# The skip term of a state space layer: from a diagonal matmul on TensorE to a ScalarE write into PSUM

## The diff under test

ScalarE now writes `u * D` into y's bank by two activations (Copy with a scale for each partition), at units 2, 10, 19 and 26 of its program (18 in place of 19 in the last step), ahead of that unit's decays, as soon as `y_ready` says that the bank was read. TensorE waits for that write (`y_begun`) and adds all states with `start=False`. The diagonal matrix, its build on GpSimd and its matmuls are gone. The wait for the end of attention moves from TensorE to ScalarE.

```diff
--- before.py
+++ after.py
@@ -672,12 +672,12 @@
                 values(batches - 1, tiles - 1)
                 sum_over_keys(batches - 1)
 
-            def attention_done(eng):
-                eng.wait_ge(attn_ready, (batches + 1) * chunks)
-
-            return values_last, attention_done
-
-        return run_sync, run_gpsimd, run_scalar, run_vector, run_tensor
+            return values_last
+
+        def attention_done(eng):
+            eng.wait_ge(attn_ready, (batches + 1) * chunks)
+
+        return run_sync, run_gpsimd, run_scalar, run_vector, run_tensor, attention_done
 
 
 def mamba(nc, x, attn_dram, wo_t, w_in_t, conv_w, conv_b, w_x_t, w_dt_t, dt_b, a_log, d_skip,
@@ -712,6 +712,7 @@
     ACT_ROUND, ACT_LOG0, ACT_GATE = (24, 30), 27, 4
     ACT_FIRST_Z = (0, 1, 2)
     DVE_SUM, DVE_X1, DVE_CONV = 5, (2, 4), (11, 12, 13, 15)
+    Y_BEGIN, Y_BEGIN_LAST = (2, 10, 19, 26), (2, 10, 18, 26)
     LATE_GROUPS = 3
     POOL_C, POOL_C_LAST = (10, 11, 12, 16, 19), (9, 12, 26, 28)
     C_BEHIND = 2
@@ -760,7 +761,6 @@
         mix = sb("b_mix", [P, group, width])
         norm_sb = sb("b_norm", [P, width])
         spare = sb("b_spare", [P, group * width])
-        d_diag = sb("b_d_diag", [P, inner_chunks, P])
         w_out = sb("b_w_out", [P, inner_chunks, width])
         gate = (gate_even, sb("b_gate_odd", [P, inner_chunks, T]))
 
@@ -773,7 +773,7 @@
         decay = psum("b_decay", [P, 2, SG * 2 * T])
 
         ready = sem("b_ready")
-        a_ready, diag_ready = sem("b_a_ready"), sem("b_diag_ready")
+        a_ready, y_begun = sem("b_a_ready"), sem("b_y_begun")
         wo_loaded, loaded, out_loaded = sem("b_wo_loaded"), sem("b_loaded"), sem("b_out_loaded")
         x_half_loaded, z_half_loaded = sem("b_x_half_loaded"), sem("b_z_half_loaded")
         attn_loaded, x_loaded = sem("b_attn_loaded"), sem("b_x_loaded")
@@ -991,11 +991,6 @@
 
             def front(j, par):
                 norm_rstd(j)
-                pool.wait_ge(loaded, LOADED)
-                pool.wait_ge(x_product, 1)
-                pool.tensor_tensor(d_diag[:], ident[:].unsqueeze(1).to_broadcast([P, inner_chunks, P]),
-                                   d_sb[:].unsqueeze(2).to_broadcast([P, inner_chunks, P]),
-                                   ALU.mult).then_inc(diag_ready, 1)
 
             def body(i, par, first, last):
                 j = i + 1
@@ -1036,7 +1031,7 @@
             run_steps(pool, front, body, lambda: None)
             return lambda: weigh_out(steps - 1)
 
-        def run_scalar(act, in_last_step):
+        def run_scalar(act, in_last_step, attention_done):
             act.wait_ge(ready, 7)
 
             def take_squares(t):
@@ -1126,6 +1121,14 @@
 
                 act.wait_ge(low_ready, j * 2 + h + 1)
                 act.activation(e_round[h], e_round[h], ACT.Ln, bias=1.0).then_inc(log_ready, 1)
+
+            def begin_sums(i, par, p):
+
+                act.wait_ge(y_ready, i * pairs + p + 1)
+                for cc in range(2):
+                    c = 2 * p + cc
+                    ins = act.activation(y_ps[:, cc * T:(cc + 1) * T], u[:, par, c, :], ACT.Copy, scale=d_sb[:, c:c + 1])
+                ins.then_inc(y_begun, 1)
 
             def front(j, par):
                 layernorm(j, par)
@@ -1151,6 +1154,10 @@
                 j = i + 1
                 for m in range(units):
                     p, g = m // groups, m % groups
+                    if m in (Y_BEGIN_LAST if last else Y_BEGIN):
+                        if first and m == Y_BEGIN[0]:
+                            attention_done(act)
+                        begin_sums(i, par, p)
                     if not first or m >= 2:
                         k, n = (i, m - 2) if m >= 2 else (i - 1, units + m - 2)
                         if n in on_pool(k):
@@ -1325,7 +1332,7 @@
             run_steps(dve, front, body, lambda: end_pair(steps - 1, 1, pairs - 1))
             return lambda: add_input(steps - 1, 1, True)
 
-        def run_tensor(pe, values_last, attention_done):
+        def run_tensor(pe, values_last):
             pe.sem_inc(summed, 4)
             pe.wait_ge(ready, 7)
             pe.wait_ge(wo_loaded, WO_LOADED)
@@ -1425,20 +1432,13 @@
                 for n in range(1, pairs):
                     for cc in range(2):
                         project_in_z(j, n, cc)
-                pe.wait_ge(diag_ready, 1)
-                attention_done(pe)
 
             def body(i, par, first, last):
                 j = i + 1
                 for m in range(units):
                     p, g = m // groups, m % groups
                     if g == 0:
-
-                        pe.wait_ge(y_ready, i * pairs + p + 1)
-                        for cc in range(2):
-                            c = 2 * p + cc
-                            pe.matmul(y_ps[:, cc * T:(cc + 1) * T], d_diag[:, c], u[:, par, c, :],
-                                      start=(cc == 0), stop=False, skip_group_check=True)
+                        pe.wait_ge(y_begun, i * pairs + p + 1)
                     wait_for_c_product(pe, i, m)
                     for s in range(SG):
                         ins = pe.matmul(y_ps[:], ident[:], drive[:, m % 4, s].rearrange("p c t -> p (c t)"),
@@ -2065,7 +2065,7 @@
         @block.scalar
         def _(act):
             attention[2](act)
-            take_last_squares, scale_last = state_space[2](act, lambda m: high_w1(act, m))
+            take_last_squares, scale_last = state_space[2](act, lambda m: high_w1(act, m), attention[5])
             mlp[2](act, take_last_squares, scale_last)
 
         @block.vector
@@ -2076,8 +2076,8 @@
 
         @block.tensor
         def _(pe):
-            values_last, attention_done = attention[4](pe)
-            project_last_out, sum_added = state_space[4](pe, values_last, attention_done)
+            values_last = attention[4](pe)
+            project_last_out, sum_added = state_space[4](pe, values_last)
             mlp[4](pe, project_last_out, sum_added)
 
 
```

## The program it belongs to

```python
x = silu(causal_dw_conv(x, conv_w, conv_b))
dt, Bm, Cm = split(einsum('bld,ed->ble', x, x_proj_w), [DTR, DTR + DS])
dt = softplus(einsum('blr,dr->bld', dt, dt_proj_w) + dt_proj_b)
deltaA = exp(dt[..., None] * A)
deltaBx = dt[..., None] * Bm[:, :, None, :] * x[..., None]
def step(h, xs):
    dA, dBx, C = xs
    h = dA * h + dBx
    y = einsum('bdn,bn->bd', h, C)      # 16 states
    return (h, y)
_, ys = scan(step, h0, xs)
y = ys + x * D
y = y * silu(z)
return einsum('bld,ed->ble', y, out_proj_w)
```

## Where the time went without the edit

| what | value |
|---|---|
| time, median of 3 runs | 3999.93 us (3994.23 to 4001.72) |
| the profiled execution's own time, and its span | 3999.69 us, 3997.6 us |
| busy over the span | PE 96%, DVE 70%, ACT 44%, POOL 32% |
| busy in 3050 to 3150 us, within the state space stage | PE 95.28, DVE 95.38, ACT 77.04, POOL 87.79 us of 100 |
| the matmuls with the diagonal matrix, L1440 | 128 records, the first at 2484.5 us, the last at 3448.7 us |
| TensorE idle before them until VectorE's gate product, L1261 | 14.6 us in 12 waits, and 11.2 us in 11 |

### Profiler output for the unedited kernel

The page is one execution under the profiler, slowest core; times in us unless marked ns, Lnnn a source line. Parts: engine busy times, 40 slices in busy tenths (PEclk is TensorE's granted clock), DMA queues, the critical chain, the costliest instruction groups (busy, mean ns, idle before and its releaser), DMA issues.

```text
span 3997.6 us, 83589 instructions
## 1 busy us (share of the span) xinstructions
PE 3833.1 (96%) x34880; PEld 2809.5 (70%) x34880; DVE 2815.2 (70%) x2964; ACT 1751.8 (44%) x3490; POOL 1285.3 (32%) x604
## 2 busy tenths in 40 slices
PE   8999999999999999999999998999999998799998
PEld 6777777777877777777777776555455554388886
DVE  5667667667657667667666756999999999855443
ACT  2324324424414423423433435777777778422221
POOL 1111111111011011011111112888888888821011
PEclk9999999999999999999999998999999999999999
DMA  4110110110110011010011023112211122120000
GB/s 155 38 43 29 39 43 29 39 43 29 38 53 31 29 51 31 29 51 31 29 51 40 33 67 101 33 37 64 59 59 34 42 64 85 37 77 22 32 23 21
DMA packets 96902, 183.73 MB, mean 46 GB/s; under 512 B 8450, under 2 KB 12930, under 8 KB 96547
## 3 DMA queue, kind: packets, MB, share of 16 engines
q1 hardware_dynamic: 96546, 178.27, 13.9%
HBM read 152.82 MB, written 25.43 MB: 45 GB/s over the span
## 4 chain that ended last, share of the span: by engine, by line
PE 78%; DVE 10%; POOL 5%; ACT 3%; issue 3%; DMA 0%; DVEq 0%; POOLq 0%; ACTq 0%; SPq 0%
PE scores L523 31%; PE scores L602 8%; PE o_acc L616 6%; PE b_y L1444 6%; PE c_acc L1961 4%; PE c_ring L1946 4%; DVE max_parts L407 4%; DVE b_decay L1299 3%; PE scores L596 3%; POOL b_drive L1009 2%; PE b_work L1356 2%; PE scores L571 2%; PE b_work L1405 2%; PE c_experts_ps L1993 1%; PE b_work L1341 1%
## 5 line engine op out<-in xcount | busy, mean ns | idle before, releaser
L244 POOL TENSOR_TENSOR c_lo<-c_raw,c_hi 128x2048 fp32r<-128x2048 f32 x64 | 294.9, 4607 | 1974.5 <-DVE c_hi L346 1974.5
L434 DVE TENSOR_TENSOR prob_sums<-prob_sums,probs 128x1024 f32<-128x1024 f32 x480 | 566.7, 1222 | 115.3 <-ACT probs L319 115.3
L1009 POOL TENSOR_TENSOR b_drive<-b_dt_u,b_bc 128x1024 f32<-128x1024 f32 x256 | 600.0, 2357 | 112.8 <-PE b_y L1444 79.0
L407 DVE TENSOR_REDUCE max_parts<-scores 128x2 f32<-128x1024 f32 x512 | 602.0, 1218 | 40.6 <-PE scores L571 40.6
L319 ACT ACTIVATE probs<-scores 128x512 f32<-128x512 f32 x1024 | 528.9, 604 | 215.3 <-PE scores L602 213.8
L399 DVE SCALAR_TENSOR_TENSOR k_lo<-scores,bk_sb,k_hi 128x512 fp32r<-128x512 f32 x256 | 192.3, 751 | 565.5 <-ACT k_hi L304 565.5
L1444 PE MATMUL b_y<-b_drive,b_ident 128*128 128x512 f32 x1024 | 497.0, 615 | 73.2 <-DVE b_drive L1310 51.9
L1299 DVE TENSOR_TENSOR_SCAN b_decay<-b_decay,b_drive 128x1024 f32<-128x1024 f32 x217 | 496.5, 2288 | 12.9 <-ACT b_decay L1167 9.2
L304 ACT ACTIVATE k_hi<-scores,bk_sb 128x512 fp32r<-128x512 f32 x256 | 176.3, 689 | 604.7 <-PE scores L523 604.7
L312 ACT COPY v_sb<-scores 128x512 f32<-128x512 f32 x240 | 140.8, 587 | 669.1 <-PE scores L523 669.1
L1167 ACT ACTIVATE b_decay<-b_dt,b_a 128x254 f32<-128x254 f32 x1024 | 425.1, 461 | 0.4
(11 more groups left out here) (231 smaller groups left out, 6506.3 us busy)
## 6 DMA issues: line engine op xcount, KB each, us to landing
c_raw<-in_ctx SPq DMA_DIRECT2D x64, 1024.0 KB, 5.2
b_bc<-bc_scratch SPq DMA_DIRECT2D x128, 256.0 KB, 4.3
c_w_raw<-in_mlp_w SPq DMA_DIRECT2D x16, 512.0 KB, 3.6
q_scratch<-v_sb SPq DMA_DIRECT2D x4, 1024.0 KB, 4.3
q_raw<-q_scratch SPq DMA_DIRECT2D x16, 256.0 KB, 5.1
q_raw<-in_x SPq DMA_DIRECT2D x16, 256.0 KB, 2.7
x_scratch<-q_raw SPq DMA_DIRECT2D x16, 256.0 KB, 5.8
attn_scratch<-attn_out_sb SPq DMA_DIRECT2D x16, 256.0 KB, 2.0
```

The source lines that it names most:

```text
L244: pool.tensor_tensor(c_lo[:, slot], c_raw[:], c_hi[:, slot].bitcast(F32), ALU.subtract).then_inc(c_lo_ready, 1)
L407: dve.tensor_reduce(max_parts[:, g, 2 * pair:2 * pair + 2, s], max_banks[:, 2 * pair:2 * pair + 2, :], AX.X, ALU.max).then_inc(max_taken, 1)
L434: dve.tensor_tensor(part, part, probs[:, u % 4], ALU.add).then_inc(summed, 1)
L1009: pool.tensor_tensor(drive[:, m % 4], dt_u[:, 2 * p:2 * p + 2, :].unsqueeze(1).to_broadcast([P, SG, 2, T]), bc[:, g, 0].unsqueeze(2).to_br ...
```

## On the chip

Run time went up by 0.57%.

The changed kernel takes 4020.53 us (4019.3 to 4021.15, 4 runs) and the kernel before 3999.09 us beside it; the ratio is 1.0057, 95% interval 1.0045 to 1.0069. It is slower, by about 21 us. The profiled execution took 4020.52 us with a span of 4018.7 us.

What follows compares the result with a forecast made beforehand. The prediction took a chain of waits across TensorE, VectorE, ScalarE and GpSimd as the bound, no engine alone. Per step plus 2.2 minus 0.86, about 1.3 us, over seven steps about 9 us slower: 4008 us, range 3990 to 4021.

Steps and rivals of the forecast that it cites:

- Late copies at the third pair: Third pair, seven of eight steps: ScalarE's copies come late, so the states' sum starts 2.2 us later, delaying VectorE too.
- 0.86 us saved at the first pair of each step: First pair: the copies finish before TensorE arrives, so taking the diagonal matmuls off it saves 0.86 us per step.
- strongest way to the other side: Third pair: TensorE over 2 us behind in most steps hides the copies; 12 us saved, 3988 us (over 0.2% faster: 0.22).

## Afterwards

### Why the prediction was right in kind and too small

**The main cause.** The change is slower because ScalarE's copies for the third pair stand in its program behind the exponentials of unit 18 and the copy of z, so that TensorE waits 2.2 to 3.8 us for them in seven of the eight steps. The gate product is VectorE's multiplication that ends a pair and frees y's bank. The spacing between the second and the third one grew by 20.5 us over seven steps, of about 21 us in all: 13.6 us because the sum starts later, and 6.9 us because TensorE's clock fell behind the wait in four of the steps. With only this pair put back on the diagonal matmul the kernel took 3995.74 us beside 3994.94 of the kernel before; with only this pair on ScalarE it took 4017.77 us; with the copies one unit earlier it took 3997.69 us.

**Late copies at the third pair: right in the main.** The forecast had the states' sum start 2.2 us later in each of seven steps, 15.4 us. Measured from the gate product, it was 1.4 to 1.5 us later in three steps and 2.2 to 2.4 us in four, 13.6 us in all. The fifth step, from which the 2.2 us were read, is one of the three: ScalarE's exponentials started there 0.89 us behind the gate product, and 1.71 us before the change. What moved them is not shown. The way on was as forecast: the projection came later, ScalarE's wait for it grew from 2.16 to 3.55 us in the fifth step, and the scan behind idled 2.13 us, in place of 0.73.

**The price of the wait: a term was missing.** The forecast priced TensorE's wait by its length alone. In four of the seven steps the granted clock fell to 1.2 GHz behind the wait (0.56 of full speed over the next 3.5 us in the fourth step), the four records of the sum took 3.40 us in place of 1.98, and the next gate product came 1.7 us later: 6.9 us in all. When TensorE was given 1.9 us of extra matmuls ahead of the wait, with the copies as late as in the changed kernel, six of seven steps kept 2.4 GHz, and this term shrank to 2.0 us.

**0.86 us saved at the first pair of each step, 6 us: this failed.** The forecast took the diagonal matmuls, once off TensorE there, as 0.86 us off the end of each step. It saw that ScalarE's next exponentials would start as much later behind the copies, and put nothing for it. The matmuls are off TensorE there, and in the fifth step the copies end at 2998.91, before TensorE's sum starts at 2999.28, without a wait. The saving also shows: the spacing that ends with that step's first gate product fell from 34.03 to 33.13 us. But the next one rose from 34.74 to 35.54. The chain of waits of the changed kernel across the two shows it starting on TensorE and passing over GpSimd to VectorE (start us, us, what):

```profile
2999.44 1.72 PE b_y L1444 x4
...
3020.72 4.61 POOL b_drive L1004 x2
...
3034.43 4.46 DVE b_drive L1306 x2
...
3046.22 2.22 DVE b_decay L1306
...
3057.97 1.23 DVE b_drive L1317
```

The timelines show where the 0.86 us went. Near the head of the fifth step, in the kernel before, VectorE idles 0.73 us for a projection by TensorE (in brackets idle time and its releaser):

```profile
2986.77 1.66 ACT L1167 ACTIVATE b_decay<-b_dt,b_a 128x254 f32<-128x254 f32 x4
...
2988.56 2.29 DVE L1299 TENSOR_TENSOR_SCAN b_decay<-b_decay,b_drive 128x1024 f32<-128x1024 f32 x1
...
2992.84 0.69 DVE L1221 TENSOR_TENSOR b_x<-b_work,b_x 128x512 f32<-128x512 f32 x1 [0.73 <-PE b_work L1341]
```

In the changed kernel TensorE is early and that wait is gone, but the scan ahead of it now idles 0.61 us:

```profile
3000.30 1.67 ACT L1174 ACTIVATE b_decay<-b_dt,b_a 128x254 f32<-128x254 f32 x4
...
3002.00 2.30 DVE L1306 TENSOR_TENSOR_SCAN b_decay<-b_decay,b_drive 128x1024 f32<-128x1024 f32 x1 [0.61 <-POOL b_drive L1004]
...
3005.47 0.68 DVE L1228 TENSOR_TENSOR b_x<-b_work,b_x 128x512 f32<-128x512 f32 x1
```

With the two copies in front of them, the exponentials start 4.18 us behind the gate product ahead of them, where it was 3.39 us, and the scan starts as they end, at 3001.97. The bracket names a product of GpSimd that ended at 3001.99; but before the change this scan started 0.67 us ahead of the end of that same product, so it does not need it. The wait changes places with the copies: from the second to the seventh step the scan idles 0.61 to 0.63 us in the changed kernel and 0.59 to 0.62 us with three of four pairs on ScalarE and the third by matmul, without a wait for the projection; with only the third pair on ScalarE it is the projection again, 0.73 to 0.75 us, and no wait at the scan. So ScalarE's copies spare TensorE 0.86 us there and cost VectorE nearly as much. VectorE is busy for 66.53 of the 68.77 us of the two spacings before, and for 66.43 of 68.67 after. That the saving does not reach the end is shown by the time too: with three of four pairs on ScalarE and the third by matmul, the ratio was 1.0001.

**The sum.** Forecast: 15.4 us less 6 us, about 9, which gives 4009 us and was put at 4008. (Its strongest way to the other side, 3988 us, lay outside its own range.) Measured: 13.6 us of late sums and 6.9 us of lower clock, with almost nothing saved. The way was right; the measured 4020.53 us stands at the upper edge of the range, 4021, because one term was missing, the lower clock, and another was counted that is worth almost nothing, the 0.86 us.

Some 2 us of the profiled difference lie behind the last gate product; no run was made on them.

### What to carry to other kernels

When work moves to a less busy engine, look up what stands ahead of it in that engine's program at the moment the consumer needs it: here ScalarE's share of 77% busy said nothing, and one unit's place was worth 20 us. A short stretch on the chain of waits is a saving only if the move puts nothing as long in the way of another engine: here the copies that spared TensorE 0.86 us stood ahead of exponentials that VectorE needed, and VectorE's wait only changed its place. And price a new TensorE wait with the clock behind it, not with its length alone.

### What the runs showed of the hardware

TensorE's clock can fall behind a single wait, and the length of the wait alone does not tell whether it will. At the third pair of the first seven steps the granted clock was 1.00 over the 6 us ahead of the second gate product in each of these kernels. In the changed kernel it kept 2.4 GHz behind waits of 2.20 to 2.22 us in three steps. With only the third pair on ScalarE it kept 2.4 GHz behind 2.22, 2.75 and 2.86 us, and fell behind 2.16, 2.22, 2.23 and 4.43 us. With the extra matmuls ahead of the wait it fell once, behind 2.19 us. TensorE's own work just ahead was the same matmuls each time within a kernel. The Trainium skill, on "TensorE: Matmul & The Clock Gate", section "HAM oscillation — how this bites in real kernels", describes kernels whose gaps put the clock down again and again; here the clock fell behind all five waits of 3.21 us or more at this place, which agrees.

The copies cost 457 to 486 ns each for 128x256 and forced no reload of ScalarE's function table, with 30 loads ahead of exponentials in both kernels: in the fifth step they stand between a logarithm that ends at 2998.14 and the load for the exponentials at 2999.00, 1.28 us, which was there before as well. The Trainium skill, on "ScalarE: Activation LUTs", section "Table sets: the hidden batching unit", says that copy is in every set; these rows agree.
